# A gated cross-attention and MoE block on one core: where W2 is transposed, scaled and split, and which memory it uses

### Which function is being tuned?

```python
xn = rms(hidden_states, g1)
q = rope(xn @ qgroup(w_q).T); k = rope(qgroup(xn @ qgroup(w_k).T)); v = qgroup(xn @ qgroup(w_v).T)
attn = softmax(causal(q @ k.T / sqrt(128)))          # 8 heads, 2 key/value heads
h = hidden_states + (attn @ v) @ qgroup(w_o).T
hn = rms(h, g2)
rw = top2(softmax(hn @ w_gate.T))                    # 8 experts
for e in range(8):
    up = silu(hn @ qgroup(w1[e]).T) * (hn @ qgroup(w3[e]).T)
    moe += rw[:, e] * (up @ qgroup(w2[e]).T)         # w2[e]: 128 x 448
```

### Which lines change?

The work on W2 is done expert by expert in steps 26 to 32, all of it in bank 6. Quantising and dequantising W2 start one step earlier. The scaled copies have eight buffers in place of two, in memory that up to then belongs to the keys, values and normalised inputs of batches 0 to 2. The wait for the low parts is moved from ahead of the first `gate_up` to ahead of the first `down`. The diff, cut to its core:

```diff
-        W2_STEP = G - H - LAG
+        W2_STEP = G - H - LAG - 1
+        W2_AT = {G - H + 2: (0,), G - H + 3: (1,), G - H + 4: (2,), G - H + 5: (3,), G - H + 6: (4, 5),
+                 G - 1: (6,), G: (7,)}
         def w2_uses(g):
-            at = (g - G) * W2_USES // LAG
-            return range(at, at + W2_USES // LAG) if g >= G else ()
-        def w2_bank(n):
-            return bank[(0, 1, 5)[n % 3]]
+            return W2_AT.get(g, ())
...
+        early = ExitStack()
+        xnT_hi = [sb(early, f"xnT_hi{b}", [P, S], F32R, "right") for b in range(B - 1)]
...
+        kT = [sb(early, "kT_even", [P, KVH, S], side="right"), sb(sbk, "kT_odd", [P, KVH, S])]
+        Vint = [sb(early, "v_int_even", [P, NT, KVH, P], F32R, "right"),
+                sb(sbk, "v_int_odd", [P, NT, KVH, P], F32R)]
...
+        W2S = sb(scaled, "w2_scaled", [P, E_, EC, 2, D], side="right")
+        scaled.close()
+        W2T = sb(ctx, "w2T_hi_lo", [P, E_ * EC * 2 * D], F32R, "right")
...
             def w2_T(n):
                 pe.wait_ge(w2deq_s, -(-(k + 1) * PAIR // W2G))
-                if n < 3:
-                    pe.wait_ge(exp_s, 3 * G)
-                    pe.wait_ge(qcs_s, 2 * G)
-                else:
-                    pe.wait_ge(w2s_s, n - 2)
+                misc_free(w2s_s, n + 1)
...
             def down(i):
                 pe.wait_ge(ulo_s, i + 1)
+                if i == 0:
+                    pe.wait_ge(w2lo_s, W2_USES)
...
             tile_T(0)
-            pe.wait_ge(w2lo_s, W2_USES)
...
             def w2_scale(n):
                 dve.wait_ge(w2t_s, n + 1)
-                if n >= 2:
-                    dve.wait_ge(w2lo_s, n - 1)
+                if n == 0:
+                    dve.wait_ge(vint_s, B * NT)
+                    dve.wait_ge(kt_mm, B * KVH)
+                    dve.wait_ge(pv_s, G - H)
+                    dve.wait_ge(qk_s, 3 * (G - H))
...
             # GpSimd, in step g, after send and prep_k and ahead of hidden, dequant and prep_v
+                for n in w2_uses(g - 1):
+                    w2_lo(n)
...
-            for n in range(W2_USES):
+            for n in w2_uses(G):
                 w2_lo(n)
```

More of the change, by code:

```diff
@@ L1 @@
 from contextlib import ExitStack
+import math
 import numpy as np
@@ L142, in sem, with sb @@
             return ctx.enter_context(nc.semaphore(name))
-        def sb(scope, name, shape, dt=F32):
-            return scope.enter_context(nc.sbuf_tensor(name, shape, dt))
+        def sb(scope, name, shape, dt=F32, side="left"):
+            return scope.enter_context(nc.sbuf_tensor(name, shape, dt, side=side))
         X = sb(ctx, "x_res", [P, B * NT, D])
@@ L203, in block_kernel @@
         x1T = sb(sa, "x1T", [P, B, S])
-        EA = sb(sa, "xprobs_ff", [P, B, FJ * S])
+        EA = sb(sa, "xprobs_ff", [P, B, FJ * S], side="right")
         qxT = sb(sa, "qxT", [P, B, S])
@@ L225, in block_kernel @@
         Li = sb(sbk, "router_idx", [P, NT, E_], U32)
[L226 to L229, removed]
+        early = ExitStack()
+        xnT_hi = [sb(early, f"xnT_hi{b}", [P, S], F32R, "right") for b in range(B - 1)]
+        xnT_lo = [sb(early, f"xnT_lo{b}", [P, S], F32R, "right") for b in range(B - 1)]
+        xnT_hi.append(sb(sbk, "xnT_hi_last", [P, S], F32R))
+        xnT_lo.append(sb(sbk, "xnT_lo_last", [P, S], F32R))
+        KVY = sb(early, "kv_y", [P, NT, 2 * KVH, P], side="right")
+        kro = sb(early, "k_rope_tmp", [P, 2, KVH, P], side="right")
         T1 = sb(sbk, "q_cos", [P, 2, S])
@@ L232, in block_kernel @@
         Qr = sb(sbk, "q_rope", [P, 2, S])
-        kT = sb(sbk, "kT", [P, 2, KVH, S])
-        Vint = sb(sbk, "v_int", [P, 2, NT, KVH, P], F32R)
+        kT = [sb(early, "kT_even", [P, KVH, S], side="right"), sb(sbk, "kT_odd", [P, KVH, S])]
+        Vint = [sb(early, "v_int_even", [P, NT, KVH, P], F32R, "right"),
+                sb(sbk, "v_int_odd", [P, NT, KVH, P], F32R)]
+        sb(early, "unused", [P, S], side="right")
         kvmax, kvmin, kvscl, kvinv, kvlo, kvhi, kvtmp = (sb(sbk, f"kv_{n}", [P, B * NT * 2 * KVH]) for n in
@@ L245, in block_kernel @@
         ab.close()
+        early.close()
+        scaled = ExitStack()
+        W2S = sb(scaled, "w2_scaled", [P, E_, EC, 2, D], side="right")
+        scaled.close()
+        W2T = sb(ctx, "w2T_hi_lo", [P, E_ * EC * 2 * D], F32R, "right")
         AB_BYTES = 4 * (H * (D + D // 2) + 2 * 2 * KVH * P + 4 * S + P + H)
@@ L250, in block_kernel @@
         sb(ctx, "kept", [P, (AB_BYTES + KEPT_BYTES) // 4])
-        W2T = sb(ctx, "w2T_hi_lo", [P, E_ * EC * 2 * D], F32R)
-        w2tmp = sb(ctx, "w2_scaled", [P, 2, EC, D])
         HT = sb(ctx, "tile_rows", [P, HT_N, ROW])
@@ L652, in prep_kv @@
                 wh = WkvT_hi[:, :, :]
-                pe.matmul(dst, tok(xnT_hi[:, b, :], t), wh, start=True, stop=False)
-                pe.matmul(dst, tok(xnT_lo[:, b, :], t), wh, start=False, stop=False)
-                pe.matmul(dst, tok(xnT_hi[:, b, :], t), WkvT_lo[:, :, :], start=False, stop=True)\
+                pe.matmul(dst, tok(xnT_hi[b], t), wh, start=True, stop=False)
+                pe.matmul(dst, tok(xnT_lo[b], t), wh, start=False, stop=False)
+                pe.matmul(dst, tok(xnT_hi[b], t), WkvT_lo[:, :, :], start=False, stop=True)\
                   .then_inc(kv_mm, 1)
@@ L720, in q_half @@
                 for k, w in ((0, WqT[:, h, 0:P]), (256, WqT[:, h, D // 2:D + D // 2])):
-                    pe.matmul(bank[5][:, k:k + 256], w, xnT_hi[:, b, c], start=True, stop=False)
-                    ins = pe.matmul(bank[5][:, k:k + 256], w, xnT_lo[:, b, c], start=False, stop=True)
+                    pe.matmul(bank[5][:, k:k + 256], w, xnT_hi[b][:, c], start=True, stop=False)
+                    ins = pe.matmul(bank[5][:, k:k + 256], w, xnT_lo[b][:, c], start=False, stop=True)
                 ins.then_inc(q_mm, 1)
@@ L735, in scores @@
                         w = (qt + 1) * P
-                        pe.matmul(bank[bk][:, at:at + w], tok(Qr[:, g % 2, :], qt), kT[:, b % 2, h // REP, 0:w],
+                        pe.matmul(bank[bk][:, at:at + w], tok(Qr[:, g % 2, :], qt), kT[b % 2][:, h // REP, 0:w],
                                   start=True, stop=False)
@@ L767, in pv @@
                 for kt in range(NT):
-                    w = Vint[:, b % 2, kt, h // REP, :]
+                    w = Vint[b % 2][:, kt, h // REP, :]
                     c = slice(PT_AT[kt], PT_AT[kt] + PT_N[kt])
@@ L787, in w2_T @@
                         at = (2 * k + par) * FFN + c * P
-                        ins = pe.transpose(w2_bank(n)[:, (2 * c + par) * 64:(2 * c + par + 1) * 64],
+                        ins = pe.transpose(bank[6][:, (2 * c + par) * 64:(2 * c + par + 1) * 64],
                                            RAW1[rows, at:at + P], CST[rows, CS["ident"][0] + rows.start:
@@ L1120, in prep_T3 @@
                 dve.wait_ge(xnhi_s, b + 1)
-                dve.scalar_tensor_tensor(xnT_lo[:, b, :], bank[6][:, :], cs("g1"), xnT_hi[:, b, :].bitcast(F32),
+                dve.scalar_tensor_tensor(xnT_lo[b][:, :], bank[6][:, :], cs("g1"), xnT_hi[b][:, :].bitcast(F32),
                                          ALU.mult, ALU.subtract).then_inc(xnlo_s, 1)
@@ L1140, in w2_scale @@
                 dve.wait_ge(w2t_s, n + 1)
-                if n >= 2:
-                    dve.wait_ge(w2lo_s, n - 1)
-                dve.tensor_tensor(w2tmp[:, n % 2, :, :].rearrange("p c (m a) -> p c a m", a=2),
-                                  w2_bank(n)[:, :].rearrange("p (c a m) -> p c a m", a=2, m=64),
+                if n == 0:
[3 more added lines that the diff above has]
+                    dve.wait_ge(qk_s, 3 * (G - H))
+                dve.tensor_tensor(W2S[:, n, :, 1, :].rearrange("p c (m a) -> p c a m", a=2),
+                                  bank[6][:, :].rearrange("p (c a m) -> p c a m", a=2, m=64),
                                   S3[:, n, :].unsqueeze(2).unsqueeze(3).to_broadcast([P, EC, 2, 64]),
@@ L1553, in prep_T3 @@
                 act.wait_ge(t3_s, b + 1)
-                act.activation(xnT_hi[:, b, :], bank[6][:, :], ACT.Copy, scale=cs("g1")).then_inc(xnhi_s, 1)
+                act.activation(xnT_hi[b][:, :], bank[6][:, :], ACT.Copy, scale=cs("g1")).then_inc(xnhi_s, 1)
             def w2_hi(n):
                 act.wait_ge(w2s_s, n + 1)
-                act.activation(w2_part(n, 0), w2tmp[:, n % 2, :, :], ACT.Copy).then_inc(w2hi_s, 1)
+                act.activation(w2_part(n, 0), W2S[:, n, :, 1, :], ACT.Copy).then_inc(w2hi_s, 1)
             def scale_w2(n):
@@ L1586, in prep_kT @@
                 act.wait_ge(kt_mm, KVH * b + kv + 1)
-                act.activation(kT[:, b % 2, kv, :], bank[6][:, :], ACT.Copy).then_inc(kT_s, 1)
+                act.activation(kT[b % 2][:, kv, :], bank[6][:, :], ACT.Copy).then_inc(kT_s, 1)
             def exps(g, n0, n1):
@@ L1846, in prep_v @@
                     pool.wait_ge(pv_s, H * (b - 1))
```

(4 more changed lines are left out.)

### What did one profiled run look like?

The page is one execution under the profiler, slowest core; times in us unless marked ns, Lnnn a source line. Parts: engine busy times, 40 slices in busy tenths (PEclk is TensorE's granted clock), DMA queues, the critical chain, the costliest instruction groups (busy, mean ns, idle before and its releaser), DMA issues.

```text
span 649.4 us, 10717 instructions
## 1 busy us (share of the span) xinstructions
PE 505.3 (78%) x3106; PEld 418.7 (64%) x3106; DVE 494.7 (76%) x1365; ACT 329.0 (51%) x773; POOL 376.3 (58%) x623
## 2 busy tenths in 40 slices
PE   3685798842988999877698866997757898999990
PEld 3664758831655679655587645775546787999990
DVE  8989996989898987976688775886913458777771
ACT  2564475214576675663456745665523263455540
POOL 3106758354348963986737867766673164643373
PEclk9976988965899999897798968999965899999996
DMA  8960113000000000000000000000011011221222
GB/s 328 399 270 1 61 55 114 1 1 1 0 2 2 0 2 2 1 1 26 9 1 2 0 10 25 1 1 2 16 47 38 4 39 46 66 58 44 84 79 71
DMA packets 20218, 30.96 MB, mean 48 GB/s; under 512 B 2719, under 2 KB 17064, under 8 KB 19394
## 3 DMA queue, kind: packets, MB, share of 16 engines
q1 hardware_dynamic: 17666, 26.04, 11.6%
q0 software_dynamic: 2496, 4.24, 2.0%
HBM read 15.41 MB, written 15.78 MB: 48 GB/s over the span
## 4 chain that ended last, share of the span: by engine, by line
PE 33%; DVE 33%; POOL 16%; ACT 9%; issue 7%; DMA 1%; POOLq 0%; SPq 0%; DVEq 0%; ACTq 0%
PE bank L505 4%; PE bank L736 4%; POOL sorted_rows L1895 4%; DVE neg_max L1173 3%; PE bank L671 3%; PE bank L885 3%; ACT probsT_hi L1613 3%; ACT probs L1599 3%; PE bank L754 2%; DVE bn_parts L920 2%; DVE raw_odd L989 2%; POOL probs L1860 2%; POOL raw_odd L1741 2%; DVE probsT_lo L1191 2%; DVE z_norm_hn_rows L936 1%
## 5 line engine op out<-in xcount | busy, mean ns | idle before, releaser
L736 PE MATMUL bank<-kT,q_rope 128*128 128x256 f32 (+3 forms) x256 | 99.7, 487 | 12.3 <-ACT probs L1599 11.0
L1860 POOL TENSOR_SCALAR probs<-probs,inv_sum 128x512 f32<-128x512 f32 (+3 forms) x128 | 65.9, 534 | 57.9 <-DVE inv_sum L1181 57.9
L1191 DVE SCALAR_TENSOR_TENSOR probsT_lo<-bank,kv_scale,probsT_hi 128x512 fp32r<-128x512 f32 (+3 forms) x128 | 65.6, 542 | 39.1 <-ACT probsT_hi L1613 39.0
L1599 ACT ACTIVATE probs<-bank,neg_max 128x256 f32<-128x256 f32 (+3 forms) x128 | 67.2, 535 | 43.0 <-DVE neg_max L1173 42.9
L1940 POOL DMA_INDIRECT moe_out<-moe_rows,tile_rows x46 | 45.5, 989 | 71.4 <-DVE moe_rows L1421 66.8
L1613 ACT ACTIVATE probsT_hi<-bank,kv_scale 128x512 fp32r<-128x512 f32 (+3 forms) x128 | 64.6, 536 | 25.9 <-PE bank L754 25.7
L754 PE MATMUL bank<-consts,probs 128*128 128x128 f32 x320 | 49.9, 292 | 21.5 <-POOL probs L1860 21.5
L736 PEld LDWEIGHTS bank<-kT,q_rope 128*128 128x128 f32 x256 | 42.7, 205 | 29.9 <-ACT probs L1599 15.9
L1173 DVE TENSOR_REDUCE neg_max<-bank 128x1 f32<-128x256 f32 (+3 forms) x128 | 56.3, 479 | 1.6 <-PE bank L739 1.4
L754 PEld LDWEIGHTS bank<-consts,probs 128*128 128x128 f32 x320 | 38.4, 151 | 27.1 <-POOL probs L1860 23.2
L721 PE MATMUL bank<-xnT_hi,wqT_int 128*128 128x256 f32 x128 | 39.5, 327 | 19.1 <-DVE q_sin L1165 18.9
(11 more groups left out here) (279 smaller groups left out, 1507.9 us busy)
## 6 DMA issues: line engine op xcount, KB each, us to landing
sorted_rows<-h_res SPq DMA_DIRECT2D x9, 975.0 KB, 25.5
raw_odd<-in_raw SPq DMA_DIRECT2D x2, 1792.0 KB, 10.2
tile_rows<-sorted_rows SPq DMA_DIRECT2D x46, 65.0 KB, 1.9
moe_tokens<-moe_out SPq DMA_DIRECT2D x8, 256.0 KB, 3.4
raw_even<-in_raw SPq DMA_DIRECT2D x1, 1792.0 KB, 7.4
raw_even<-in_raw SPq DMA_DIRECT2D x1, 1280.0 KB, 9.3
pack<-in_pack SPq DMA_DIRECT2D x1, 1152.0 KB
x_res<-in_x SPq DMA_DIRECT2D x4, 256.0 KB, 3.7
```

Of the source, the lines that this page charges most:

```text
L736: pe.matmul(bank[bk][:, at:at + w], tok(Qr[:, g % 2, :], qt), kT[:, b % 2, h // REP, 0:w], start=True, stop=False)
L1191: ins = dve.scalar_tensor_tensor(PTl[:, c:c + w], bank[bk][:, at:at + w], kvscl[:, v:v + 1], PTh[:, c:c + w].bitcast(F32), ALU.mult, ALU.s ...
L1599: ins = act.activation(EB[:, g % 3, E_AT[qt]:E_AT[qt] + w], bank[bk][:, at:at + w], ACT.Exp, bias=nmx[:, g % 4, qt:qt + 1], accum_out=esum ...
L1860: ins = pool.tensor_scalar(e, e, rinv[:, g % 4, qt:qt + 1], 1.0, ALU.mult, ALU.mult)
```

### What were the times without the change?

| | |
|---|---|
| median time | 652.42 us |
| time of the profiled execution | 651.33 us |
| its span | 649.4 us |
| TensorE matmul busy | 505.3 us (78%) |
| VectorE busy | 494.7 us (76%) |
| GpSimd busy | 376.3 us (58%) |
| ScalarE busy | 329.0 us (51%) |
| granted TensorE clock, mean | 0.89 of full |
| chain that ended last | TensorE 33%, VectorE 33%, GpSimd 16%, ScalarE 9%, issue 7% |

### Faster or slower?

New time over old: 1.0159, so slower.

The changed kernel takes 661.60 us (median of 4 runs, 660.76 to 664.83) against 651.88 us for the kernel before in the same session: ratio 1.0159, 95% interval 1.0121 to 1.0198. That is 9.7 us by the medians and 10.4 by the ratio, which is estimated on its own. The profiled execution is the slowest of the four, 664.83 us with a span of 662.7; two more executions on record took 664.70 and 662.67 us.

The account below looks back on a forecast made before the run. No single engine was taken to bound it, but a chain of waits through four engines per head, ending through GpSimd. 12.5 us added less 7.2 removed gave 5.3 slower: 657.7 us, range 651.5 to 662.0.

Parts of the forecast that it names:

- What the end gives back: From last division to first gate product: 17.6 us falls to 10.4 without the W2 round trips, giving back 7.2.
- Step 30: Two experts share bank 6; second transpose waits for a scaling behind routing, so ScalarE begins the next head 5.6 us later.
- Quantising one step earlier: Clipping one step earlier loads step 22 but relieves step 29: about +0.5 us.
- Behind the sends of batch 1: Step 23, GpSimd: the first group dequantised follows these sends, +1.5 us.
- GpSimd's low part in step 27: One low part stands on GpSimd's path in step 27: +1.2 us.
- TensorE's wait in step 26: TensorE waits for the projection's reader and transposes ahead of the product with V: +1.2 us.
- Two low parts ahead of the last division: Step 31: GpSimd makes two low parts between the sends and the last division, +2.5 us.
- The sum: Whole kernel: 12.5 us added, 7.2 removed, so 5.3 slower, 657.7 us.
- The other side: Step 30's stall made up in slack behind the sends, leaving GpSimd's 5.2 us: 649.5 us; chance of faster 0.14.

Follow-up runs that it names:

- five such moves together: Changed kernel with expert 5 later, W2 transposes behind product with V, scaling ahead of routing, two low parts behind last division, quantising back: 651.26 us, ratio 0.9990.

### Why the forecast had the direction right and half of the size

The main cause: moved into the last batch's heads, the work on W2 stands ahead of ready work in the in-order lists of the engines, and delays GpSimd's last division by about 17 us, while the end gets 7.2 us shorter. The largest piece is one step (head 29 to head 30, 7.0 us), where TensorE and ScalarE both wait for a scaling that VectorE does only after routing. With that scaling put ahead of routing, and nothing else changed, the distance between the two divisions fell from 15.0 to 9.9 us and the time from 661.6 to 654.5 us (ratio to the kernel before 1.0063 in place of 1.0159). With five such moves together the delay of the last division fell to 7.1 us and the time to 651.26 us, the kernel before within the error.

Point by point. The lag of a head is the start of its division less that in the kernel before, counted from head 20.

- **What the end gives back.** Forecast 7.2 us, since W2 no longer stands between the last head's transposes and its product with V. Measured: 17.6 us before and 10.4 after, from the last division to the first gate product. Right, and about the same (10.3 to 10.9) in the six kernels with work moved.
- **Step 30.** Forecast 5.6 us for the second transpose's wait behind routing, measured 7.0. The mechanism held, mis-sized by 1.4 us. The forecast took the durations at full clock. After a rest of 5.37 us TensorE's granted clock was 0.50, so the eight transposes took 1.09 us where the forecast had 0.5, the product with V 2.7 us where it had 1.8, and the next head's eight transposes 1.91 instead of about 1.0. It also missed that ScalarE waits by itself: with expert 5 moved out of the step, so that TensorE had no transposes to wait with, ScalarE still waited 5.38 us and 3.3 of the 7.0 us stayed.
- **Quantising one step earlier.** This is the step that failed: "Clipping one step earlier loads step 22, but relieves step 29: about +0.5". With quantising put back the lag of head 22 went from 2.3 us to 0.0, so steps 21 and 22 paid 2.3 us. Of these 1.5 arise in step 21, which the forecast left out: ScalarE scales a group of W2 there (1.63 us) ahead of the copy of the output, in a batch in which it also scales keys and values. Timeline of the changed kernel:

```profile
364.25 1.63 ACT L1588 ACTIVATE kv_y<-kv_y,consts,kv_inv 128x128 f32<-128x128 f32 x4
365.79 1.63 ACT L1572 ACTIVATE raw_odd<-raw_odd,consts,q_inv 128x128 f32<-128x128 f32 x4
...
367.33 0.57 ACT L1631 ACTIVATE oT<-bank 128x512 f32<-128x512 f32 x1
```

The copy starts 5.26 us after the division of head 20, against 3.71 in the kernel before. Step 22, where VectorE's clip is new and which the forecast named, paid the other 0.8. Nor did step 29 get shorter than before. The move does take the clip away there: with quantising put back the step adds 5.8 us. But expert 3's transposes wait in it for the routing maximum, ahead of the product with V, a wait that the forecast put at nothing, so it still adds 0.8 us in three kernels that differ from the changed one only elsewhere, and 2.4 in the changed kernel's own profiled execution. That is 3.1 us against 0.5.

- **Behind the sends of batch 1**, one group dequantised: forecast 1.5, measured 1.3. **GpSimd's low part in step 27:** 1.2 and 1.1 to 1.2. **TensorE's wait in step 26:** 1.2 and 1.5 (1.9 in the changed kernel's profiled execution). **Two low parts ahead of the last division:** 2.5 and 2.8; put behind it, 2.5 us of lag went away. These sizes came out within 0.3 us; but in step 26 the product with V put ahead of the transposes left 1.4 us, since ScalarE then waits there.
- **The sum.** With the changed kernel's own steps 30 and 31 and the other kernels' heads up to 29: 3.1 + 1.3 + 1.5 + 1.2 + 7.0 + 2.8 = 16.9 us added, 7.2 given back, so 9.7; measured 661.60 - 651.88 = 9.7 (10.4 by the ratio). The forecast had 12.5 and 5.3. The terms are taken from several executions, so an agreement to a tenth is partly luck. The changed kernel's profiled execution has a lag of 19.8 us: 2.9 more, at heads 25, 26 and 29. In the first and the last of these places TensorE's granted clock was lower (0.61 from 410 to 412 us and 0.50 from 456 to 458, against 1.00 in both places with the scaling moved ahead of routing).
- **The other side**, a faster kernel because the stall of step 30 hides in the slack behind the sends, did not occur: the sends stand behind the division of head 30 in GpSimd's list, so the stall delays them too. They began at 481.5 us instead of 464.9.

The first view that should have been read longer is the one of each engine's list, for every step in which something is put in. The Trainium skill, page "Perfetto Trace Analysis", section "Tensor Engine Instruction (MATMUL, LD_WEIGHTS)", says that ScalarE, VectorE and GpSimd take instructions strictly first in, first out, and that TensorE can only pull weight loads ahead. By that rule each of the eight experts is four possible stalls; the traces agree: TensorE idled 5.37 us with the product with V ready behind its transposes, and ScalarE, with expert 5 moved, 5.38 us with the output's copy ready behind the high part.

### What carries over to other kernels?

Work moved off the end into a busy pipeline is cheap only where every engine meets it with its input ready, and even then it can cost its own length on an engine in the chain (GpSimd's low part in step 27: 1.1 to 1.2 us); for each place, ask what the engine that feeds it does just before, and what ready work stands behind it. Put short work that two other engines wait for ahead of long work that none waits for, as here the scaling (0.68 us) ahead of routing (3.4 us). And count a stall of TensorE with the slower clock that follows it, not only by its own length.

### What did the runs show of the hardware beyond that?

- Four instructions that clip 128x128 values took together 1.26 to 2.81 us on VectorE. The two longest (2.79 and 2.81), in step 29 of the two kernels with quantising put back, are those beside which GpSimd's query addition ends and a low part of W2 begins; in the kernel before, with the addition alone beside it, the same clip took 1.95. So the two engines seem to hinder each other there; no run isolates it. The Trainium skill, page "SBUF — State Buffer", section "Who interferes with whom", says that an operation of this kind can need the port pair that VectorE shares with GpSimd, and that the second to issue then waits; the trace fits that but doesn't prove it.
- A rest of 5.37 us was followed by a granted clock of 0.50 for six more (470 to 476 us in the changed kernel), while with a rest of 2 us in the same step, the scaling moved ahead of routing, the clock stayed at 1.00. A rest of 2.4 us in step 29, in the kernel with all five moves, was again followed by 0.50 up to 460 us. Whether it falls differs between executions: in step 29 the changed kernel's product with V ran at the slow clock after a rest of 1.5 us, and the head took 1.5 us longer than in three kernels with the same order and the same rest.
